# Four fused transformer stages: semaphores cleared by other engines, first loads moved, and new step orders in L0, L1 and L3

### Which function is being tuned?

```python
def _L0(x, ctx, mask):              # 16 heads of 16, MLP of 1024
    h = layer_norm(x)
    q, k, v = h @ q_w + q_b, ctx @ k_w + k_b, ctx @ v_w + v_b
    attn = softmax(where(mask, q @ k.T * scale, lowest))
    hidden = (attn @ v) @ cproj_w + cproj_b + x
    return hidden + gelu(layer_norm(hidden) @ fc_w + fc_b) @ proj_w + proj_b

def _L1(x, state):                  # time-mix with a scan over tokens, then a gated FFN
    xa = _ln(x); sx = shifted(xa) - xa
    xk, xw, xv, xr, xg = xa + sx * (maa_stack + tanh((xa + sx * maa_x) @ maa_w1) @ maa_w2)
    w = exp(-exp(time_decay + tanh(xw @ td_w1) @ td_w2))
    r, k, v, g = xr @ Wr.T, xk @ Wk.T, xv @ Wv.T, silu(xg @ Wg.T)
    for t: a = k_t v_t^T; out_t = r_t (u * a + s); s = a + w_t * s
    x1 = x + (group_norm(out) * g) @ Wo.T
    xc = _ln(x1); sx2 = shifted(xc) - xc
    return x1 + sigmoid((xc + sx2*maa_r) @ Wfr.T) * (relu((xc + sx2*maa_k) @ Wfk.T)**2 @ Wfv.T)

def _L2(x, ctx):                    # two cross attentions, 16 heads of 128, then an MLP
    x = x + cross_attention(layer_norm(x), ctx, w1)
    x = x + cross_attention(layer_norm(x), ctx, w2)
    return x + gelu(layer_norm(x) @ w_fc1 + b_fc1) @ w_fc2 + b_fc2

def _L3(x, ctx, mask):              # 32 query heads on 8 key heads of 8, mask, last norm
    o = softmax(q @ k.T * scale + mask) @ v
    return layer_norm(o @ Wo + bo + x) * gamma + beta
```

### What does the change do?

Semaphores of L0 are cleared by four engines, a quarter each, and those of a following stage by SyncE, between transfers. L0's first context is loaded right behind the first x. The step that did a layer norm's statistics, its variance plus epsilon and the scaling in one is split into `ln_statistics` and `ln_scaled` on VectorE, with other steps between them in the lists of L0 and L3, and the addition of epsilon goes to GpSimd (`ln_root`). The softmax's first step is split likewise (`masked`, `shifted`). The lists of L0, L1 and L3 get new orders. In the cross stage the common wait for `setup` goes, and the first split of the key and query weights is moved among the steps. The diff, cut to its core:

```diff
         self.nc.gpsimd.tensor_tensor(ln.rstd[:], ln.ve[:], self.neg_half[:, 0:NP], ALU.pow
                                      ).then_inc(s.rstd, 1)
-    def ln_normalise(self, dve, ln, s, src, dst, n, eps=1e-5):
+    def ln_root(self, pool, ln, s, n, eps=1e-5):
+
+        pool.wait_ge(s.mv, NP * n + NP)
+        self.nc.gpsimd.nop(nofuse=True)
+        self.nc.gpsimd.tensor_scalar(ln.ve[:], ln.mv[:, :, 1], eps, None, ALU.add).then_inc(s.ve, 1)
+        self.ln_rstd(pool, ln, s, n)
+
+    def ln_statistics(self, dve, ln, s, src, n):
         v = self.nc.vector
         for t in range(NP):
@@ -128,8 +135,10 @@
         v.nop(nofuse=True)
         for t in range(NP):
             v.bn_aggr(ln.mv[:, t, :], ln.stats[:, t, :]).then_inc(s.mv, 1)
-        dve.wait_ge(s.mv, NP * n + NP)
-        v.tensor_scalar(ln.ve[:], ln.mv[:, :, 1], eps, None, ALU.add).then_inc(s.ve, 1)
+
+    def ln_scaled(self, dve, ln, s, src, dst, n):
+
+        v = self.nc.vector
         dve.wait_ge(s.rstd, n + 1)
         for t in range(NP):
...
         self.sems = sems
         self.load = load
-    def start_counts(self, nc):
-        for s, _ in self.sems:
-            nc.gpsimd.sem_clear(s)
-        for s, per in self.sems:
+    def start_counts(self, engine, share=slice(None)):
+        for s, per in self.sems[share]:
+            engine.sem_clear(s)
             if per:
-                nc.gpsimd.sem_inc(s, per)
+                engine.sem_inc(s, per)
...
-            def load_mask(i):
+            def load_first(i):
                 if first_trip(i):
+                    sp.dma_start(ctxT[:], cv[0]).then_inc(ctx_loaded, 16)
                     for b2 in range(2):
                         src = dram["key_mask"].rearrange("(n t) k -> t n k", t=2)[b2]
                         sp.dma_start(key_mask[64 * b2:64 * b2 + 64, :, :],
...
                 sp.dma_start(x_in[:], xv[i - 1]).then_inc(x_loaded, 16)
             def load_ctx(i):
+                if first_trip(i):
+                    return
                 sp.wait_ge(v_ps, 2 * i)
...
                 sp.wait_ge(out_ready, i + 1)
                 sp.dma_start(ov[i - 1], outt[:]).then_inc(stored, 16)
+            def clear_following(i):
+                if isinstance(i, int) and i == TRIPS - 1:
+                    following.start_counts(nc.sync)
+
             def load_following(i):
                 if last_trip(i):
-                    sp.wait_ge(next_cleared, 1)
                     sp.wait_ge(stored, 16 * 2)
                     following.load(sp)
-            pr.staggered(sp, [(3, load_x), (3, load_mask), (2, load_ctx), (2, load_res),
-                              (1, load_following), (0, store)])
+            pr.staggered(sp, [(3, load_x), (3, load_first), (2, load_ctx), (2, load_res),
+                              (0, clear_following), (1, load_following), (0, store)])
             sp.wait_ge(stored, 16 * TRIPS + 16)
...
                 nc.gpsimd.tensor_tensor(hb[:], hid[:], pr.row("L0_xattn_proj_b", NP), ALU.add
                                         ).then_inc(hb_ready, 1)
-            def clear_following(i):
-                if first_trip(i):
-                    following.start_counts(nc)
-                    nc.gpsimd.sem_inc(next_cleared, 1)
-
             pr.staggered(pool, [
-                (0, residual), (0, mlp_residual), (0, mlp_rstd), (2, front_rstd),
-                (1, normalise(0)), (1, normalise(1)),
-                (1, clear_following)])
+                (0, mlp_rstd), (2, front_rstd), (1, normalise(0)), (1, normalise(1)),
+                (1, residual), (1, mlp_residual)])
...
                     ).then_inc(s_masked, 1)
+                return step
+
+            def shifted(t):
+                def step(i):
                     dve.wait_ge(s_masked, 2 * i + t + 1)
                     nc.vector.tensor_reduce(mx[:, t, :], sc[t][:], AX.X, ALU.max
                                             ).then_inc(s_max, 1)
...
                                         ).then_inc(out_ready, 1)
             pr.staggered(dve, [
-                (0, mlp_norm), (1, keys), (1, values(0)), (0, mlp_weighted),
-                (1, softmax_in(0)), (1, softmax_in(1)), (2, front_norm), (1, softmax_sum(0)),
-                (1, softmax_sum(1)), (2, front_weighted), (2, mask_in_place), (1, values(1)), (0, mlp_out),
-                (1, hidden)])
+                (0, mlp_norm), (1, values(0)), (0, mlp_norm_scaled), (0, mlp_weighted),
+                (1, keys), (4, mask_in_place), (2, front_norm), (1, masked(0)),
+                (2, front_norm_scaled), (1, shifted(0)), (1, masked(1)), (1, shifted(1)),
+                (1, softmax_sum(0)), (1, softmax_sum(1)), (1, values(1)), (0, mlp_out),
+                (2, front_weighted), (1, hidden)])
...
             def values(t):
                 def step(i):
+                    pe.wait_ge(weights_in, 16 * 3)
+                    pe.wait_ge(ctx_loaded, 16 * (i + 1))
                     if t == 1:
                         pe.wait_ge(k_ready, 4 * i + 4)
                     elif not first_trip(i):
...
                 return step
             pr.staggered(pe, [
-                (1, queries), (1, keys), (0, mlp_turn), (1, values(0)), (1, scores(0)),
-                (1, values(1)), (0, mlp_up(0)), (1, scores(1)), (0, mlp_up(1)), (0, mlp_up(2)),
-                (0, mlp_up(3)), (0, mlp_down(0)), (0, mlp_down(1)), (2, front_turn),
-                (1, turn(0)), (1, turn(1)), (1, attend), (1, output)])
+                (1, values(0)), (1, keys), (0, mlp_turn), (1, queries), (0, mlp_up(0)),
+                (1, scores(0)), (0, mlp_up(1)), (1, scores(1)), (0, mlp_up(2)), (0, mlp_up(3)),
+                (1, values(1)), (0, mlp_down(0)), (0, mlp_down(1)), (1, turn(0)), (1, turn(1)),
+                (1, attend), (2, front_turn), (1, output)])
...
                 sp.dma_start(ov[i - 1], outt[:]).then_inc(stored, 16)
             pr.staggered(sp, [(4, load_weights), (4, load_x), (3, load_group_norm), (1, load_res),
-                              (1, load_following), (0, store)])
+                              (0, clear_following), (1, load_following), (0, store)])
             sp.wait_ge(stored, 16 * TRIPS + 16)
         @block.gpsimd
...
-                (2, front_edge), (3, clear_following), (1, read_out(0)), (1, read_out(1)),
-                (1, read_out(2)), (0, back_edge), (0, gate), (2, mixed(0)), (2, mixed(1)),
-                (2, mixed(2)), (2, mixed(3)), (0, back_norm), (1, read_out(3)),
-                (1, read_out(4)), (0, back_shift), (2, late_setup), (3, front_norm),
-                (1, read_out(5)), (1, read_out(6)), (2, initial), (1, read_out(7)),
-                (2, mixed(4)), (0, final)])
+                (2, front_edge), (0, back_edge), (1, read_out(0)), (1, read_out(1)),
+                (1, read_out(2)), (0, gate), (2, mixed(0)), (2, mixed(1)), (2, mixed(2)),
+                (2, mixed(3)), (0, back_norm), (1, read_out(3)), (1, read_out(4)),
+                (0, back_shift), (1, read_out(5)), (1, read_out(6)), (3, front_norm),
+                (1, read_out(7)), (3, late_setup), (2, mixed(4)), (2, initial), (0, final)])
         @block.scalar
...
             pr.staggered(act_e, [
                 (1, decay), (2, front_turned), (0, square), (0, deviation), (1, receptance),
-                (2, shift_tanh), (0, group_norm), (1, gate), (2, decay_in),
-                (0, back_normalise), (0, back_turned), (2, decay_out), (1, late_setup),
-                (0, ffn_in), (3, front_normalise), (2, value), (2, key), (0, ffn_gate)])
+                (2, shift_tanh), (0, group_norm), (2, decay_in), (1, late_setup),
+                (0, back_normalise), (2, decay_out), (0, back_turned), (2, value), (1, gate),
+                (0, ffn_in), (2, key), (0, ffn_gate), (3, front_normalise)])
         @block.vector
...
                                        op0=ALU.add, op1=ALU.mult).then_inc(mo_ready, 1)
             pr.staggered(dve, [
-                (1, product(0)), (1, product(1)), (0, gathered), (1, scan(0)), (2, shift),
-                (1, bonus_out), (2, shifted_in), (1, product(2)), (1, scan(1)), (1, scan(2)),
-                (1, product(3)), (0, group_norm), (0, normalised), (2, mix(0)), (2, mix(1)),
-                (2, mix(2)), (1, product(4)), (2, mix(3)), (2, mix(4)), (0, back_norm),
-                (0, back_statistics), (1, product(5)), (1, scan(3)), (1, scan(4)),
-                (3, front_norm), (0, back_key), (1, product(6)), (0, back_receptance),
-                (1, scan(5)), (1, scan(6)), (1, product(7)), (1, scan(7)), (1, gate),
-                (2, bonus_in), (0, ffn_out)])
+                (1, product(0)), (1, product(1)), (0, gathered), (1, product(2)), (2, shift),
+                (1, scan(0)), (2, shifted_in), (1, scan(1)), (1, scan(2)), (0, group_norm),
+                (0, normalised), (1, bonus_out), (1, product(3)), (2, mix(0)), (2, mix(1)),
+                (2, mix(2)), (2, mix(3)), (1, product(4)), (0, back_norm),
```

(110 more changed lines are left out.)

7 lines of the change are left out of this document (removed).

### What does the profiler show before the change?

The page is one execution under the profiler, slowest core; times in us unless marked ns, Lnnn a source line. Parts: engine busy times, 40 slices in busy tenths (PEclk is TensorE's granted clock), DMA queues, the critical chain, the costliest instruction groups (busy, mean ns, idle before and its releaser), DMA issues. The chain is left out here.

```text
span 3806.7 us, 79455 instructions
## 1 busy us (share of the span) xinstructions
PE 3486.9 (92%) x30080; PEld 3063.9 (80%) x30080; DVE 2414.2 (63%) x4233; ACT 1449.6 (38%) x2677; POOL 1248.6 (33%) x1155
## 2 busy tenths in 40 slices
PE   5888868999985999999999999999999997999996
PEld 4777755666664999999999999999999996777775
DVE  4666637888873555555555555555655554888886
ACT  2333323444332334443333434444333342444443
POOL 1222215766762222222222222222222221333433
PEclk9999988999997999999999999999999998999998
DMA  2111110000002111121111211112111112111110
GB/s 82 33 33 33 36 52 17 17 24 25 17 20 75 31 44 33 33 89 34 33 33 41 84 36 39 33 33 67 56 33 33 40 37 60 36 34 43 33 43 18
DMA packets 174262, 151.76 MB, mean 40 GB/s; under 512 B 51712, under 2 KB 169312, under 8 KB 174048
## 3 DMA queue, kind: packets, MB, share of 16 engines
q1 hardware_dynamic: 169376, 144.49, 12.6%
q10 hardware_dynamic: 4800, 6.10, 0.5%
HBM read 121.19 MB, written 29.36 MB: 40 GB/s over the span
## 5 line engine op out<-in xcount | busy, mean ns | idle before, releaser
L1892 DVE TENSOR_TENSOR x_oT_lo<-psum,x_oT_hi 128x512 fp32r<-128x512 f32 x256 | 177.1, 692 | 258.2 <-ACT x_oT_hi L1761 258.2
L1755 ACT COPY x_pT<-psum 64x256 f32<-64x256 f32 x256 | 93.9, 367 | 620.7 <-PE psum L1998 616.0
L1683 POOL TENSOR_TENSOR x_pn<-x_sc,x_rs 128x512 f32<-128x512 f32 x128 | 134.3, 1049 | 577.2 <-DVE x_rs L1866 577.2
L1740 ACT ACTIVATE x_qT<-psum,x_bq_scaled 128x256 f32<-128x256 f32 x512 | 214.7, 471 | 161.4 <-PE psum L1920 161.4
L160 PE MATMUL psum<-l_wproj,l_act 128*128 128x256 f32 x1024 | 229.6, 382 | 29.7 <-ACT l_act L2229 14.9
L1732 ACT ACTIVATE x_kT<-psum,cols 128x256 f32<-128x256 f32 x512 | 214.7, 470 | 106.9 <-PE psum L1920 105.3
L906 POOL TENSOR_TENSOR l_m<-l_rT,l_st 128x512 f32<-128x512 f32 x128 | 202.2, 1599 | 140.7 <-DVE l_st L1163 118.2
L160 PEld LDWEIGHTS psum<-l_wproj,l_act 128*128 128x128 f32 x1024 | 191.9, 190 | 67.4 <-ACT l_act L409 21.3
L2012 PE MATMUL psum<-x_pT,x_v 128*128 128x128 f32 x2048 | 238.9, 275 | 1.7 <-DVE x_pT L1885 1.7
L1851 DVE TENSOR_REDUCE x_mx<-psum 128x8 f32<-128x520 f32 x128 | 88.9, 694 | 233.3 <-PE psum L1977 233.3
L2012 PEld LDWEIGHTS psum<-x_pT,x_v 128*128 128x128 f32 x2048 | 234.2, 192 | 2.1 <-issue 1.9
(11 more groups left out here) (266 smaller groups left out, 9011.9 us busy)
## 6 DMA issues: line engine op xcount, KB each, us to landing
x_ctxT<-in_ctxT SPq DMA_DIRECT2D x64, 256.0 KB, 2.7
scratch<-l_outt SPq DMA_DIRECT2D x32, 256.0 KB, 2.2
l_x_in<-scratch SPq DMA_DIRECT2D x32, 256.0 KB, 2.8
l_x_res<-scratch SPq DMA_DIRECT2D x32, 256.0 KB, 3.1
x_x_in<-scratch SPq DMA_DIRECT2D x32, 256.0 KB, 2.9
cross_part<-x_outt SPq DMA_DIRECT2D x32, 256.0 KB, 2.4
x_x_res<-cross_part SPq DMA_DIRECT2D x32, 256.0 KB, 3.4
x_x_in<-cross_mid SPq DMA_DIRECT2D x32, 256.0 KB, 3.0
```

The source lines that it names most:

```text
L1683: nc.gpsimd.tensor_tensor(pn[t][:], sc[t][:, :, 0:S], rs[:, t, :].unsqueeze(2).to_broadcast([P, H, S]), ALU.mult).then_inc(p_ready, 1)
L1740: nc.scalar.activation(qT[:, h, :], bank(PS, 4 + h // 2, [2, T])[:, h % 2, :], ACT.Identity, bias=bq_scaled[:, hs, h:h + 1], scale=SCALE). ...
L1755: nc.scalar.copy(dst, src).then_inc(pT_ready[1], 1)
L1892: nc.vector.tensor_tensor(oT[1][part], bank(PS, (5, 6, 7, 0)[n], [4, P]), oT[0][part].bitcast(F32), ALU.subtract).then_inc(o_lo, 1)
```

### How long did it take before?

| what | us |
|---|---|
| time, median of 3 runs | 3800.16 (3799.16 to 3803.02) |
| profiled execution, its own time | 3808.84 |
| its span in the trace | 3806.7 |
| TensorE busy | 3486.9 (92%) |
| VectorE busy | 2414.2 (63%) |
| ScalarE busy | 1449.6 (38%) |
| GpSimd busy | 1248.6 (33%) |
| one trip of L0, L1, L3, by the spacing of stores or loads | 30.3, 36, 36.1 |

### What was predicted before the run?

TensorE was taken to set the pace, with idle gaps, in L0, L1 and L3. Gains of 8 + 26 + 10 + 10 + 5 = 59 us, of which 52 were kept, gave 3748 us; range 3700 to 3806 us.

### What happened to the run time?

The edit cost 0.76% of the run time.

The changed kernel takes 3829.05 us (median, 3825.89 to 3836.40) against 3801.47 us of the kernel before on the same chip: a ratio of 1.0076, 95% interval 1.0058 to 1.0093. It is slower by 27.6 us, outside the range that was given.

What follows compares the result with a forecast made beforehand.

Steps and rivals of the forecast that it cites:

- the term for L1: L1's loop: the new order removes 0.6 us of TensorE's idle time a trip, 10 us faster.
- 1.6 us a trip: L0: values first and the next trip's transpose fill 1.6 of 3.5 us idle in each of 16 trips, 26 us.
- the 4.11 us wait for the hidden sum: L0's trip turn: TensorE waits for VectorE's hidden sum before keys, 4.1 us in the second trip; partly filled.
- The start: Start-up: shared semaphore clearing saves about 5 us, and the sooner context load removes a 2.99 us wait; together about 8 us.
- the 10 us forecast: L3: 0.6 us a trip, 10 us, as VectorE no longer sits through the wait for GpSimd's root.
- the stage turns: Cross stage's sooner first steps and the other stage turns: about 5 us; the cross stage's steady part gives nothing.
- The way to slower that was named: L1 and L3: serial chain stretched 2 us a trip, 64 us, against 34 us gained, giving 3830 us; slower 0.18.

### Why was the prediction wrong?

The forecast was 3748 us, faster by 52 us; the change took 3829.05 us, slower by 27.6 us. The step that failed is the term for L1, 0.6 us a trip or 10 us to be gained from TensorE's idle time. The main cause is the new step lists of L1: with the old lists in their place, and everything else of the change kept, the kernel took 3752.56 us, 49.8 us faster than before.

- **L1, forecast 10 us faster, was 58 us longer by its stores.** The forecast took the 46 us in which TensorE stood idle in 490 us of L1's loop as room that a new order would fill by a fifth. It did not follow which VectorE step each TensorE step waits for. VectorE's new list puts the bonus product (the u term of L1's output, times v) behind the group norm's reciprocal (1.73 us) and normalisation (0.69 us), and TensorE, at its mix product (with `maa_w2`), then stands idle for 3.2 to 3.4 us in every trip, where it stood 1.15 us for the tanh.
- **That wait is mostly paid twice.** In nine of thirteen trips the granted clock fell behind the idle stretch to 0.50, the 1.2 GHz level (for some 10 us in the trip that was read by windows), and these trips took 40.5 to 41.5 us; in the other four, with the same wait, it stayed at 1.00, and they took 37.3 to 37.6 us. Seven useless products in the gap held the clock at 1.00, the loop's trips at 37.4 us, and took the kernel to 3796.20 us: against the kernel before on each chip, from 27.6 us slower to 9.1 us faster. So 32 us (by the nine trips) to 37 us (by this run) of the 77 us that the lists cost are clock. Moving only the bonus product back in the kernel before lengthened the trip from 35.9 to 41.0 us and the time by 63 us, in a single run.
- **The clock was not in the sum at all.** The trace of before showed it: trips of 36.75 us, at a clock of 0.95, alternated with trips of 35.05 us at 1.00. The forecast took their mean as the trip. The Trainium skill's page "TensorE: Matmul & The Clock Gate", in its section on HAM oscillation, tells of a loop whose waits between bursts of matmuls send the engine back to half its clock. The trace after agrees in nine trips, with 0.50 behind the wait of 3.37 us, and not in the four that kept 1.00.
- **The rest of the 77 us is idle time at full clock and a longer start.** At full clock the new trip is 2.3 us longer than the old one at full clock (37.36 for 35.05 us), with TensorE as busy (31.9 us): the difference is idle time. TensorE's new list puts the two decay products, and ffn_in and ffn_gate, back to back, each pair with a ScalarE step between; it waits 0.47 and 0.78 us there. Moved apart, at a clock held at 1.00, the trip fell from 37.42 to 36.63 us and the kernel to 3773.14 us, 18.5 us more. The third such pair (centre and variance, 0.69 us) is tied to VectorE's list: with it moved apart too, VectorE's shift came late, TensorE waited 3.35 us for it, and the time rose to 3859.55 us. Some 15 us of the loss lie ahead of L1's first store; 4.9 us of them are TensorE's wait of 7.78 us, 2.85 us with the old lists, for a shift that stands behind GpSimd's copy of weights. Of the 22 us left between the run with two pairs moved and the old lists, 10 us lie ahead of the first store and 11 us in the trips; which steps cause them was not tested.
- **L0 was near in size, not in place.** 1.6 us a trip were forecast, 26 us in all, and a trip fell from 30.79 us (the spacing of its stores; the 30.3 us of the table of before is too low) to 29.35 us, 18.8 us in all between L0's first and last store. But the 4.11 us wait for the hidden sum was that of the second trip only; in a steady trip before, TensorE waited 3.4 us in six places (0.93, 0.81, 0.50, 0.47, 0.35 and 0.29 us), and after it 1.6 us in three (1.10, 0.32 and 0.22 us).
- **The start was forecast at 8 us and brought 4.4 us by the first store.** The loads did start 5.4 us sooner, and the context no longer came late; but VectorE's list put the mask's step ahead of the first norm, and TensorE's first instruction moved from 15.16 to 26.10 us.
- **L3 and the stage turns.** L3 fell by 0.3 us a trip (36.12 to 35.82 us), 7 us in all, for the 10 us forecast. The cross stage gained 9.8 us where 5 us were forecast for it and the stage turns together: TensorE's idle time ahead of its first instruction fell from 19.52 to 10.32 us, as these two lines of the timelines, before and after, show.

```profile
1211.29 1.09 PE L142 MATMUL psum<-consts,x_xn 128*128 128x128 f32 x4 [19.52 <-DVE x_xn L1827]
```

```profile
1237.02 1.08 PE L151 MATMUL psum<-consts,x_xn 128*128 128x128 f32 x4 [10.32 <-DVE x_xn L1852]
```

The turn to L1 brought nothing here, since L1's first store came 4.3 us later behind L0's last than before; with L1's old lists it came 11 us sooner.

- **The way to slower that was named was in part the right one, and its 3830 us lie next to the measured time by luck.** It was a serial chain longer by 2 us a trip in L1 and L3, from GpSimd's moved work and VectorE's new orders. VectorE's new order did lengthen L1, by 2.3 us a trip at full clock; but the clock was missing, L3 grew shorter, and the work moved to GpSimd (the layer norm's epsilon) is in L0 and L3, not in L1.

### What carries over to other kernels?

Where several engines run fixed lists of steps, a reorder is judged step by step: for each step of the engine that sets the pace, which step of another engine releases it, and what now stands ahead of that one. A wait of a few us on TensorE has to be priced with the clock that it can lose behind it; a trip's length at a granted clock of 1.00 and below it, read by windows, gives both prices separately. Steps of TensorE that depend on each other through another engine want a step of other work between them, and a list can be kept or dropped stage by stage: here the change without L1's new lists was worth 50 us.

### What did the runs show of the hardware that was not expected?

The same waits went with either level of the clock. In the changed kernel each of thirteen trips had four to five waits of TensorE, 5.2 to 5.5 us in all, the longest 3.2 to 3.4 us: nine ran at 0.88 to 0.92 (some 41 us), four at 1.00 (37.4 us). With the bonus product and product(3) both ahead of the reciprocal the waits were of at most 1.30 us, 4.5 to 5.3 us in all: two of the first three trips ran at 0.96 and one at 0.91 (38.7 to 39.9 us), all others at 1.00 (37.57 us). With the bonus product alone moved forward, waits of 1.24 and 1.35 us with 1.2 us of products between them, two trips ran at 0.96 and 0.91 and took 38.31 and 39.96 us. So neither the idle time in all nor the longest wait settles by itself whether a trip loses the clock, and what does stays open. Filling the gap settled it: with useless products ahead of the long wait the loop's trips ran at 1.00. Seven (3.29 us) fitted the gap and made the kernel 37 us faster against the kernel before on each chip; twelve (5.45 us) overran it and cost all that they gave.
